# Down projection of a transformer block: the last 64 rows of high and low weights stacked into one operand, and input slices loaded during the last gate/up tile

### What does this kernel compute?

```python
def _layernorm(x, axis=-1, eps=1e-05):
    m = jnp.mean(x, axis=axis, keepdims=True)
    v = jnp.var(x, axis=axis, keepdims=True)
    return (x - m) / jnp.sqrt(v + eps)

def _L0_ffn_ref(x, w_gate, w_up, w_down):        # INTER = 2752, HIDDEN = 1024
    xf = x.astype(jnp.float32) / 128.0
    gate = jnp.einsum('bsh,ih->bsi', xf, w_gate)
    up = jnp.einsum('bsh,ih->bsi', xf, w_up)
    inter = jax.nn.silu(gate) * up
    inter_q = jnp.trunc(jnp.clip(inter * 128.0, -128.0, 127.0)).astype(jnp.int8)
    down = jnp.einsum('bsi,hi->bsh', inter_q.astype(jnp.float32), w_down)
    out = jnp.trunc(jnp.clip(down * 128.0, -128.0, 127.0)).astype(jnp.int8)
    return out

x = L0_attn_x                                    # [1, 2048, 1024] float32
...
sa, ca, ga, sb, cb, gb = (mod[:, 0], mod[:, 1], mod[:, 2], mod[:, 3], mod[:, 4], mod[:, 5])
...
h = _layernorm(x, axis=-1) * (1 + ca) + sa
x = x + ga * _L0_attn_ref(h, L0_attn_Wq, L0_attn_Wk, L0_attn_Wv, L0_attn_Wo, L0_attn_bo)   # 32 query heads, 8 key/value heads of 32
h = _layernorm(x, axis=-1) * (1 + cb) + sb
x = x + gb * _L0_ffn_ref(h, L0_ffn_w_gate, L0_ffn_w_up, L0_ffn_w_down)
return x
```

### What was edited?

In slice 21 the 64 high rows of the down weights stay in partitions 0 to 63 and the 64 low rows go into partitions 64 to 127 of the same operand. To that end the raw weights and the int8 inputs of this slice are loaded twice, once into each half of the partitions; one matmul over 128 rows then takes the place of two over 64. Slices 4 to 7 and 8 to 15 are loaded within the last gate/up tile, as soon as the second and the third of its four token blocks have freed the memory below them; the groups of slices are cut anew for it (4-7, 8-15 in place of 4-9, 10-15). Pass B casts an input tile with two instructions in place of three.

```diff
--- before.py
+++ after.py
@@ -1470,6 +1470,10 @@
     return raw[:, DN_PRE * DN_W:DN_PRE * DN_W + DN_FIRST * T // 4].bitcast(I8).rearrange("p (k t) -> p k t", t=T)
 
 
+CUT = 16
+GROUPS = [slice(DN_FIRST, CUT // 2), slice(CUT // 2, CUT), slice(CUT, IT - 1), slice(IT - 1, IT), slice(0, DN_FIRST)]
+
+
 def load_first_inter(sp, raw, inter_dram, loaded):
 
     sp.dma_start(first_inter(raw), inter_dram[0:DN_FIRST].rearrange("k p t -> p k t")).then_inc(loaded, 16)
@@ -1488,9 +1492,22 @@
         late = [place(nc, BIG + (40 + 36 * i) * 1024, f"dn_wd_{n}", [P, IT - DN_EARLY, NB], F32R) for i, n in enumerate(("hi", "lo"))]
         self.w = [[early[0][:, k, n] if k < 3 else early[1][:, n] if k < DN_EARLY else late[n][:, k - DN_EARLY] for k in range(IT)]
                   for n in range(2)]
+        self.inter = [place(nc, offset, f"dn_inter_{i}", [P, n, T], I8) for i, (offset, n) in enumerate(((R0, CUT), (R3, IT - CUT)))]
+        self.i_loaded = [sem(f"inter_loaded{i}") for i in range(len(GROUPS))]
         self.raw, self.first = shared[0][:, 0:DN_PRE * DN_W].rearrange("p (k n) -> p k n", n=DN_W), first_inter(shared[0])
         self.lhs = [place(nc, R2 + i * 4 * T // 2, f"dn_inter_f{i}", [P, T // 2], F32R) for i in range(2)]
         self.loaded, self.w_hi, self.w_split, self.a_done = sem("preloads"), sem("wd_hi"), sem("wd_split"), sem("inter_slice_done")
+
+    def inter_of(self, ks):
+        return self.inter[ks.start // CUT][:, ks.start - ks.start // CUT * CUT:ks.stop - ks.start // CUT * CUT]
+
+    def load_inter(self, sp, inter_dram, i):
+        ks = GROUPS[i]
+        parts = [(slice(0, P), slice(0, P))]
+        if ks.stop == IT:
+            parts = [(slice(0, LASTI), slice(0, LASTI)), (slice(LASTI, P), slice(0, LASTI))]
+        for into, r in parts:
+            sp.dma_start(self.inter_of(ks)[into], inter_dram[ks, r, :].rearrange("k p t -> p k t")).then_inc(self.i_loaded[i], 16)
 
     def weights_hi(self, act, k):
         self.nc.scalar.copy(self.w[0][k], self.raw[:, k]).then_inc(self.w_hi, 1)
@@ -1545,12 +1562,14 @@
         def is_first(i):
             return isinstance(i, int) and i == 0
 
-        def store_inter(eng, i, last):
+        def store_inter(eng, i, last, between=()):
             rows = slice(P - LASTI, P) if last else slice(0, P)
             for n in range(QB):
                 eng.wait_ge(out_done, n + 2 + i * QB)
                 eng.dma_start(inter_dram[i, 0:LASTI if last else P, n * NB:(n + 1) * NB], out[n % 2][rows, :]
                               ).then_inc(last_stored if last else out_stored, 16)
+                if n in between:
+                    between[n](eng)
 
         @block.sync
         def _(sp):
@@ -1590,7 +1609,16 @@
             load_down(sp, shared[0], wd_t, dn.loaded)
             sp.wait_ge(out_stored, 16 * QB * (IT - 1))
             load_first_inter(sp, shared[0], inter_dram, dn.loaded)
-            store_inter(sp, IT - 1, True)
+
+            def lower_half(sp):
+                sp.wait_ge(u_acc, 3 + QB * (IT - 1))
+                dn.load_inter(sp, inter_dram, 0)
+
+            def upper_half(sp):
+                sp.wait_ge(u_acc, 4 + QB * (IT - 1))
+                dn.load_inter(sp, inter_dram, 1)
+
+            store_inter(sp, IT - 1, True, {1: lower_half, 2: upper_half})
 
         @block.gpsimd
         def _(pool):
@@ -1720,8 +1748,7 @@
         def sem(name):
             return ctx.enter_context(nc.semaphore("dn_" + name))
 
-        CUT = 16
-        inter = [sb("inter_0", [P, CUT, T], I8, R0), sb("inter_1", [P, IT - CUT, T], I8, R3)]
+        inter, inter_of, i_loaded = dn.inter, dn.inter_of, dn.i_loaded
         offs = in_order(R3 + (IT - CUT) * T, 4 * 4 * W, 4 * W, 4 * W)
         work = sb("work", [P, 4, W], F32, offs[0])
         xt = [sb(f"x1_part{i}", [P, W], F32, (BIG + (24 + 2 * i) * 1024, BIG + 134 * 1024)[i // 2]) for i in range(NXB)]
@@ -1734,8 +1761,6 @@
         gwork = work[:, 0]
         acc = [bank(nc, n, f"down_acc{i}") for i, n in enumerate((2, 5, 6, 7, 3, 4, 0, 1))]
 
-        GROUPS = [slice(DN_FIRST, 10), slice(10, CUT), slice(CUT, FULL), slice(FULL, IT), slice(0, DN_FIRST)]
-        i_loaded = [sem(f"inter_loaded{i}") for i in range(len(GROUPS))]
         ring_loaded = [sem(f"wd_loaded{i}") for i in range(RING)]
         w_hi, w_split, w_used, g_loaded = dn.w_hi, dn.w_split, sem("wd_used"), sem("gateb_loaded")
         a_done, a_used, b_done = dn.a_done, sem("inter_slice_used"), sem("inter_tile_done")
@@ -1744,11 +1769,9 @@
         x_loaded, o_stored = [sem(f"x1_loaded{i}") for i in range(NXB)], [sem(f"out_stored{i}") for i in range(NXB)]
         dve = sem("down_dve_links")
 
-        def rows(k):
-            return slice(0, LASTI) if k == IT - 1 else slice(0, P)
-
-        def inter_of(ks):
-            return inter[ks.start // CUT][:, ks.start - ks.start // CUT * CUT:ks.stop - ks.start // CUT * CUT]
+        def terms(k):
+
+            return 1 if k == FULL else 2
 
         def evac(t):
 
@@ -1775,32 +1798,25 @@
 
             order = [(0, i) for i in range(DN_PRE, IT)] + [(1, i) for i in range(IT)]
             mine = [one for one in order if slot(*one) == slot(h, k)]
-            return 16 * (mine.index((h, k)) + 1)
+            return 16 * sum(2 if n == FULL else 1 for _, n in mine[:mine.index((h, k)) + 1])
 
         def raw_of(h, k):
             return raw[:, k, :] if h == 0 and k < DN_PRE else raw[:, slot(h, k), :]
 
         @block.sync
         def _(sp):
-            def load_inter(i):
-                ks = GROUPS[i]
-                r = rows(ks.start)
-                sp.dma_start(inter_of(ks)[r], inter_dram[ks, r, :].rearrange("k p t -> p k t")).then_inc(i_loaded[i], 16)
-
             def load_x(s):
                 toks, cols = x_part(s)
                 sp.dma_start(xt[s % NXB][:], x1_dram[toks, cols]).then_inc(x_loaded[s % NXB], 16)
 
             sp.wait_ge(*gate_up["acc"])
-            for i in range(2):
-                load_inter(i)
             sp.wait_ge(*gate_up["out"])
-            load_inter(len(GROUPS) - 1)
+            dn.load_inter(sp, inter_dram, len(GROUPS) - 1)
             for s in range(NXB):
                 load_x(s)
             sp.wait_ge(*gate_up["stored"])
-            load_inter(2)
-            load_inter(3)
+            dn.load_inter(sp, inter_dram, 2)
+            dn.load_inter(sp, inter_dram, 3)
             for s in range(NPOST - 1):
                 toks, cols = x_part(s)
                 sp.wait_ge(o_done, s + 1)
@@ -1819,9 +1835,9 @@
         @block.gpsimd
         def _(pool):
             def load_w(h, k):
-                r = rows(k)
-                pool.dma_start(raw_of(h, k)[r], wd_t[k * P:k * P + r.stop, h * W:(h + 1) * W]
-                               ).then_inc(ring_loaded[slot(h, k)], 16)
+                for r in [slice(0, LASTI), slice(LASTI, P)] if k == FULL else [slice(0, P)]:
+                    pool.dma_start(raw_of(h, k)[r], wd_t[k * P:k * P + r.stop - r.start, h * W:(h + 1) * W]
+                                   ).then_inc(ring_loaded[slot(h, k)], 16)
 
             pool.wait_ge(*gate_up["acc"])
             for k in range(DN_PRE, IT):
@@ -1842,28 +1858,27 @@
                     act.wait_ge(ring_loaded[slot(h, k)], nth_load(h, k))
                 if h:
                     act.wait_ge(w_used, k + 1)
-                nc.scalar.copy(w[0][k][rows(k)], raw_of(h, k)[rows(k)]).then_inc(w_hi, 1)
+                nc.scalar.copy(w[0][k], raw_of(h, k)).then_inc(w_hi, 1)
 
             def slice_a(h, k):
                 for i, ks in enumerate(GROUPS):
                     if h == 0 and k == ks.start and k >= DN_FIRST:
-                        act.wait_ge(i_loaded[i], 16)
+                        act.wait_ge(i_loaded[i], 32 if k == FULL else 16)
                 src = first[:, k] if h == 0 and k < DN_FIRST else inter_of(slice(k, k + 1))[:, 0]
                 n = h * IT + k
                 if n >= 2:
                     act.wait_ge(a_used, n - 1)
-                nc.scalar.copy(lhs_a[n % 2][rows(k)], src[rows(k), 0:HALF_T]).then_inc(a_done, 1)
+                nc.scalar.copy(lhs_a[n % 2][:], src[:, 0:HALF_T]).then_inc(a_done, 1)
 
             def tile_b(h, i):
                 if h == 0 and i == 0:
-                    act.wait_ge(i_loaded[len(GROUPS) - 2], 16)
+                    act.wait_ge(i_loaded[len(GROUPS) - 2], 32)
                     act.wait_ge(i_loaded[len(GROUPS) - 1], 16)
                 if h * GT + i >= 2:
                     act.wait_ge(acc_done, h * TT + GT + i - 1 if i >= 2 else (h - 1) * TT + TT - 1 + i)
                 cols = slice((GT + i) * P, (GT + i + 1) * P)
                 nc.scalar.copy(lhs_b[i % 2][:, 0:CUT, :], inter[0][:, :, cols])
-                nc.scalar.copy(lhs_b[i % 2][:, CUT:FULL, :], inter[1][:, 0:FULL - CUT, cols])
-                nc.scalar.copy(lhs_b[i % 2][0:LASTI, FULL, :], inter[1][0:LASTI, FULL - CUT, cols]).then_inc(b_done, 1)
```

(26 more changed lines are left out.)

### What does the profiler show before the change?

One profiled execution on the slowest core, in us unless ns is written; L12 is line 12 of the kernel. 1 busy time (PEld: TensorE's weight loads), 2 busy tenths in 40 slices (PEclk: granted clock), 3 DMA queues, 4 the chain that ended last, 5 costly groups with the idle time before them and its releaser, 6 DMA issues.

```text
span 3479.9 us, 45592 instructions
## 1 busy us (share of the span) xinstructions
PE 3429.6 (99%) x17128; PEld 2307.6 (66%) x17128; DVE 2245.6 (65%) x3761; ACT 1598.8 (46%) x3009; POOL 1635.8 (47%) x728
## 2 busy tenths in 40 slices
PE   7999999999999999999999999999999999999999
PEld 5787455555555555555555478888888888888787
DVE  5766777777777777777777288544444444443727
ACT  3211566666666666666666623222222222214544
POOL 1223788988998898898899800000000000001010
PEclk9999999999999999999999999999999999999999
DMA  6666655556555555656555645511111111013212
GB/s 236 197 204 207 152 105 115 119 109 124 105 124 111 109 121 109 124 106 125 107 107 117 144 157 185 157 30 30 30 30 30 30 30 31 26 42 122 98 64 88
DMA packets 197445, 370.50 MB, mean 106 GB/s; under 512 B 42192, under 2 KB 119504, under 8 KB 178832
## 3 DMA queue, kind: packets, MB, share of 16 engines
q0 software_dynamic: 39712, 203.97, 25.6%
q1 hardware_dynamic: 154096, 157.84, 16.2%
q10 hardware_dynamic: 3456, 6.29, 0.6%
HBM read 168.42 MB, written 64.87 MB: 67 GB/s over the span
## 4 chain that ended last, share of the span: by engine, by line
PE 89%; DMA 4%; DVE 3%; POOL 2%; ACT 1%; issue 1%; SPq 0%; DVEq 0%; ACTq 0%; POOLq 0%
PE att_scores L1107 15%; PE gu_gate_acc L1688 14%; PE gu_up_acc L1688 14%; PE att_scores_T L1121 13%; PE att_y_acc L1132 13%; PE down_acc L2036 4%; PE down_acc L2011 4%; PE wo_acc L1405 4%; PE qkv_qk_acc L629 3%; PE att_den_acc L822 2%; POOL att_exp_pair L950 1%; DMA qkv_wqkv_raw<-in_wmod 1%; ACT qkv_h_affine L346 1%; DMA att_exp_pair<-att_exp_pair 1%; DMA qkv_wmod_lo<-in_wmod 1%
## 5 line engine op out<-in xcount | busy, mean ns | idle before, releaser
L1040 DVE TENSOR_REDUCE att_chunk_max<-att_scores 128x1 f32<-128x512 f32 x1984 | 1212.4, 680 | 348.1 <-PE att_scores L1107 348.0
L1011 ACT ACTIVATE att_exp<-att_scores_T 128x512 f32<-128x512 f32 x2048 | 1050.2, 620 | 445.2 <-PE att_scores_T L1121 423.1
L950 POOL TENSOR_TENSOR att_exp_pair<-att_exp 128x2048 f32<-128x2048 f32 x256 | 1198.7, 4731 | 48.5 <-ACT att_exp L1011 43.8
L1132 PE MATMUL att_y_acc<-att_exp,att_v_head 128*32 128x512 f32 x4096 | 494.4, 600 | 0.0
L1552 POOL DMA_DIRECT2D inter_scratch<-gu_inter x84 | 45.2, 538 | 853.9 <-DVE gu_inter L1446 853.9
L1107 PE MATMUL att_scores<-att_kq,att_q_stack 96*128 96x512 f32 x768 | 327.5, 431 | 1.2 <-DVEq L1086 0.7
L1107 PE MATMUL att_scores<-att_k_stack,att_q_stack 96*128 96x512 f32 x768 | 325.2, 426 | 0.9 <-DVE att_chunk_max L1040 0.5
L1121 PE MATMUL att_scores_T<-att_q_stack,att_k_stack 98*128 98x512 f32 x768 | 298.8, 411 | 2.7 <-ACT att_exp L1011 2.3
L1614 ACT ACTIVATE gu_magnitude<-gu_value 128x512 f32<-128x512 f32 x88 | 55.8, 634 | 525.6 <-DVE gu_value L1646 525.6
L1121 PE MATMUL att_scores_T<-att_q_stack,att_kq 98*128 98x512 f32 x768 | 296.3, 405 | 0.7 <-ACT att_exp L1011 0.7
L1645 DVE TENSOR_TENSOR gu_rounded<-gu_up_acc,gu_rounded 128x512 f32<-128x512 f32 x88 | 60.8, 691 | 327.1 <-PE gu_up_acc L1688 327.1
(11 more groups left out here) (244 smaller groups left out, 6145.8 us busy)
## 6 DMA issues: line engine op xcount, KB each, us to landing
att_exp_pair<-att_exp_pair POOLq DMA_DIRECT2D x128, 1024.0 KB, 7.3
att_q_stack<-q_scratch SPq DMA_DIRECT2D x72, 256.0 KB, 5.7
qkv_wqkv_raw<-in_wmod POOLq DMA_DIRECT2D x32, 512.0 KB, 4.5
shared_raw<-in_wd_t POOLq DMA_DIRECT2D x34, 256.0 KB, 3.2
qkv_x_tile<-in_x SPq DMA_DIRECT2D x16, 512.0 KB, 4.1
q_scratch<-qkv_qk_out_hi POOLq DMA_DIRECT2D x32, 256.0 KB, 3.7
q_scratch<-qkv_qk_out_lo POOLq DMA_DIRECT2D x32, 256.0 KB, 4.2
y_scratch<-att_y_out SPq DMA_DIRECT2D x32, 256.0 KB, 2.7
```

Of the source, the lines that this page charges most:

```text
L950: nc.gpsimd.tensor_tensor(ps[PAIR_SLOT[j]][:], pr[2 * j % NP][:], pr[(2 * j + 1) % NP][:], ALU.add).then_inc(pair_done, 1)
L1011: nc.scalar.activation(pr[k % NP][:, h * NB:(h + 1) * NB], stp[bank_of(u, c, GH * k + h)][:], ACT.Exp, scale=INV_SQRT_DH).then_inc(exp_don ...
L1040: nc.vector.reduce_max(cmax[c % 2][:, q:q + 1], turn_buffer(u, c, q)[:], AX.X).then_inc(sm_done, steps_done(u, q))
L1132: ins = nc.tensor.matmul(yp[h * DH:(h + 1) * DH, :], vg[c // QB % 2][:, k, :], pr[k % NP][:, h * NB:(h + 1) * NB], start=(k == 0), stop=(k ...
```

### How fast was the old version?

| | before |
|---|---|
| median of 3 runs | 3479.28 us (3477.7 to 3479.97) |
| the profiled execution's own time | 3481.58 us |
| its span in the profile | 3479.9 us |
| mean granted TensorE clock | 0.996 |
| TensorE (PE) busy | 3429.6 us (99%) |
| VectorE (DVE) busy | 2245.6 us (65%) |
| ScalarE (ACT) busy | 1598.8 us (46%) |
| down_acc, line 2011, share of the chain that ended last | 4% |
| down_acc, line 2036, share of the chain that ended last | 4% |

### What happened to the run time?

About level: a run takes 0.41% less time than it did.

| | before | after |
|---|---|---|
| median, shortest to longest, of 8 runs each | 3480.72 us (3477.7 to 3485.52) | 3467.78 us (3464.49 to 3469.96) |
| span of the profiled execution | 3479.9 us | 3465.4 us |
| TensorE busy | 3429.6 us | 3416.2 us |
| matmuls | 17128 | 17095 |

The time is 0.9959 of before, 95% interval 0.995 to 0.9968: 0.41% faster, about 14 us (the two medians lie 12.9 us apart, 0.37%). It lies inside the range on record, near its upper end, 4.8 us above the predicted 3463 us.

What follows compares the result with a forecast made beforehand. TensorE was taken to bound the down projection: 14.4 us from steady-rate matmuls, 0.5 from the last tile and 1.5 from the wait sum to 16.4 us less, so 3462.9 us. Predicted 3463 us, range 3460 to 3468.

Steps and rivals of the forecast that it cites:

- The number of matmuls: Down projection on TensorE: 43 matmuls replace 44 per output tile, each priced at the steady 0.227 us.
- The row change: Pass B tiles: the 0.43 us above 44 steady matmuls comes from two 64-row matmuls and should go with 128 rows throughout.
- the change of tile: Rival for pass B's extra 0.43 us: it belongs to switching tiles, so only about 9 us go, 3470.5 us; no chance given.
- The last tile: Last output tile: two 256-column matmuls fewer save 0.26 us, perhaps the same again of row changes: 0.5 us.
- the A halves: Pass A of each column half at the steady rate: 65.81 to 63.5 us and 80.33 to 78.0 us, 2.3 us less each.
- The wait for slice 4: Start of the down projection: early load of slices 4 to 15 should take away TensorE's 1.5 us wait for input.
- VectorE at the end: After the last evacuation: no term in the sum, which held only 14.4, 0.5 and 1.5 us.
- The rival that the prediction named: Second B half: VectorE's chained steps keep tiles at 10.4 us; only A halves and wait saved, 3473 us; no separate chance.

### Why the prediction held in its main step and missed in three small ones

The main cause of the gain is on TensorE, and it has two parts of about equal size: fewer matmuls, and no more changes between 128 and 64 rows. TensorE sets the length of the down stage up to the last evacuation: with less work on VectorE that length stays as it is (313.5 us against 313.4). The stage from its first matmul to its last evacuation takes 328.3 us in an execution of the old arrangement without a wait for data, and 313.4 us with the stacked slice: 14.9 us less. With two matmuls of 128 rows for the last slice, so the old number of matmuls and no change of row count, it takes 320.5 us. So 320.5 - 313.4 = 7.1 us come from 33 matmuls fewer, and 328.3 - 320.5 = 7.8 us from the steps between 128 and 64 rows. A tile, below, is one output tile of pass B: 10.40 us before, 9.75 us after. An A half or B half is pass A or pass B of one column half.

- **The number of matmuls: right.** The prediction priced the matmuls that go at the steady distance between starts. 31 matmuls of 512 columns at the steady distance of 0.227 us and two of 256 columns at 0.13 us make 7.3 us; 7.1 us were measured. The distance between starts (5.44 us for 24 matmuls) is the price, not the recorded length of 0.389 us, which would have promised 12 us.
- **The row change: right, and more than a guess now.** The prediction put the 0.43 us by which a tile of 44 matmuls exceeded the steady rate down to the 64-row matmuls, with the change of tile as the rival. With 44 matmuls of 128 rows the tile takes 9.97 us = 44 x 0.2267, so the change of tile costs nothing. With 43 matmuls, one of them of 64 rows, it takes 10.15 us against 9.75: 0.40 us for one step in and one back. In the trace the weight load at each step does not run ahead of the matmul before. A matmul of 64 rows isn't dearer in itself: a second one between the steps adds only 0.03 us beyond its 0.227 us, and at the end of pass A, where sixteen of them follow one another, they start 0.23 us apart (3388.43 and 3388.66 us). The Trainium skill, TensorE: Matmul & The Clock Gate, "Step-by-step: what each phase is for", has the engine pull weight loads ahead when row groups don't conflict or the background buffer is the target, and the row count without effect on the load's time. The trace agrees on the load's time (0.18 us for 64 rows, 0.19 for 128) and shows the pull-ahead failing at the step from 128 to 64 rows and back. TensorEngine Tiling (Array Packing) of the Trainium skill, "Key Properties", says that changing the tiling mode drains TensorE; that fits the idle 0.35 us at the step, but no run here shows whether a matmul over 64 rows counts as another mode.
- **The last tile: mis-sized.** Predicted 0.5 us less, measured 1.0: its last evacuation came 11.30 us after the one that ended the tile before it (3473.41 - 3462.11), now 10.31 (3457.85 - 3447.54). It consists of two halves, each with a step in and a step back; the term had only a quarter of a microsecond for all of them. In the sum this hardly shows, since the A halves gave back a little less than the 2.3 us put down for each: the second took 80.26 us from its first matmul to that of the next pass and now takes 78.17, 2.1 us less. That TensorE's total came out as predicted, 14.9 us, is in that part luck.
- **The wait for slice 4: this step failed.** The prediction counted TensorE's 1.5 us wait for input slice 4, seen in the one profiled execution, as a gain. Two other executions with the same late load have no such wait, and with the early load alone the stage took 328.2 us, the same as their 328.3 (its time was 0.9999 of before, 0.999 to 1.0009, which can't tell 1.5 us from nothing). The late load took 7.2, 7.6 and 9.2 us in the three executions, and TensorE has to wait only above about 7.8 us: so the wait came in one of three. With the early load the cast of slice 4 no longer waits for the transfer. What goes is a wait of some executions, not a cost of every launch; how often it comes was not counted.
- **VectorE at the end: this step failed.** The sum had no term for it. VectorE now ends 5.15 us after the last evacuation starts (the tail) where it was 4.08 us: 1.1 us of the gain is given back, because VectorE is behind when that evacuation lands. With two multiplications a tile left out of its work (1.45 us) the tail is 4.1 us again, which shows the backlog to be the cause. The backlog has two sources. It is 1.3 us at the first fresh tile of the second B half, where VectorE needs 12.64 us from its first clip (its first step on an evacuated tile) to that of the next tiles, and TensorE now leaves it 11.33 us in place of 13.62, the last slice of pass A having half its matmuls. It then grows to 1.8 us by the sixth tile, as VectorE's period of 9.83 us a tile fitted into TensorE's 10.40 us and doesn't fit into 9.75. With one matmul of 64 rows in place of the stacked one VectorE starts the half 0.9 us behind, makes it up in tiles of 10.15 us, and the tail is 4.1 us; with tiles of 9.97 us it is 4.1 us too. So a late start costs nothing as long as the period leaves room to make it up. What a period just below 9.75 us would give was not run. The rival that the prediction named, that VectorE sets the pace and the tiles stay at 10.40 us, did not come: TensorE's tiles take 9.75 us throughout. VectorE's busy share, 80% before, hid a period of 9.83 of 10.40 us, 95%: the gaps between its chained steps and the wait for ScalarE's two results are no slack.

The account: 14.9 us from TensorE, less 1.1 us of tail, is 13.8 us, about 0.40% of 3480.72 us, with 0.41% (0.32 to 0.50) measured; the medians lie 12.9 us apart. In the two profiles the stage shrank by 16.6 us, wait included, the tail grew by 1.1, and the stage began 1.1 us later; that gives the 14.5 us between the spans, less rounding. The median lies 4.8 us above the predicted 3463 us, near the upper end of the range. Of these 4.8 us, 2.6 are the 1.1 us of tail and the 1.5 us of a wait that two of three executions didn't have; of the other 2.2 us, 1.4 are the median of before, which came out at 3480.72 us in more runs instead of 3479.28. The rest is below the scatter of the work ahead of the down stage: its start moved between 3141.6 and 3148.4 us in eight profiled executions. What makes it move was not looked into.

### What carries over to other kernels?

A remainder slice with fewer rows than the rest costs more than its matmuls: compare the distance between matmul starts at the remainder with that in the steady stream, and if high and low parts fit into one operand of full height, both costs go. Before counting a saving on the bounding engine, measure the next engine's period per tile (the distance between two like instructions), not its busy share, and check that it fits into the new tile time; check the first stretch of a pass as well, where a backlog can start. A short wait seen in one profile is to be set against the spread of the transfer that it waits for before it is put into a sum.

### What was not expected of the hardware?

- The step between 128 and 64 rows costs about 0.4 us for in and back together, nearly the same for one 64-row matmul between them (0.40 us) as for two (0.43 us). Both steps show a weight load that starts with its own matmul, not with the one before.
- The same transfer of input slices landed after 7.2, 7.6 and 9.2 us in three executions, with the transfers of the next slices' weights under way beside it.
